# Sums over 1024 columns on GpSimd, and two combining operations on VectorE, done in two halves

**Profile.** How to read it: one execution, slowest core, us unless ns; L and a number is a source line. 1 busy time by engine, 2 the same in 40 slices (tenths; PEclk the granted TensorE clock), 3 DMA queues, 4 the chain that set the end, 5 groups by cost and what they waited for, 6 DMA issues and landing times.

```text
span 2309.6 us, 74184 instructions
## 1 busy us (share of the span) xinstructions
PE 2129.9 (92%) x29954; PEld 1736.6 (75%) x29954; DVE 1648.2 (71%) x6587; ACT 1432.4 (62%) x2403; POOL 1130.7 (49%) x969
## 2 busy tenths in 40 slices
PE   2899999999999999999999999999999999999995
PEld 0777877787877787877777777787877777877873
DVE  4676777776777786777776777776777776777762
ACT  3566676665666665666656676666666656676652
POOL 4454446554446554446544446554446554446330
PEclk9899999999999999999999999999999999999997
DMA  4543454543454543454543454543454543454511
GB/s 123 119 112 87 103 120 97 129 109 93 102 123 100 122 120 81 103 122 93 129 107 93 99 121 99 129 109 85 108 124 95 129 102 90 107 119 101 120 39 47
DMA packets 244991, 243.24 MB, mean 105 GB/s; under 512 B 156282, under 2 KB 224042, under 8 KB 232234
## 3 DMA queue, kind: packets, MB, share of 16 engines
q1 hardware_dynamic: 238506, 221.70, 41.4%
q0 software_dynamic: 6144, 16.79, 2.6%
HBM read 137.66 MB, written 100.68 MB: 103 GB/s over the span
## 4 chain that ended last, share of the span: by engine, by line
PE 62%; DVE 16%; POOL 14%; issue 6%; ACT 0%; DMA 0%; POOLq 0%; SPq 0%; DVEq 0%; ACTq 0%
PE ps L836 18%; PE ps L855 15%; PE ps L848 7%; PE ps L923 6%; POOL rows L460 6%; PE ps L909 5%; PE ps L947 5%; DVE rq L758 3%; POOL h L495 3%; POOL rq L490 3%; PE ps L969 2%; PE ps L897 2%; DVE bn L673 2%; DVE rq L738 2%; DVE rows L682 2%
## 5 line engine op out<-in xcount | busy, mean ns | idle before, releaser
L490 POOL TENSOR_TENSOR rq<-rq,mx 128x512 f32<-128x512 f32 x512 | 551.8, 1093 | 723.0 <-DVE mx L758 719.3
L923 PE MATMUL ps<-ks,qs 96*128 96x128 bf16 x2048 | 501.1, 282 | 56.1 <-DVE mx L758 56.1
L758 DVE CUSTOM_DVE_ANT_0 rq<-ps,rq 128x128 f32<-128x128 f32 x2048 | 463.2, 283 | 91.4 <-PE ps L836 91.0
L511 ACT ACTIVATE rk<-ps 128x512 f32<-128x512 f32 x832 | 482.1, 631 | 52.0 <-PE ps L909 31.3
L836 PE MATMUL ps<-ident,rk 128*128 128x128 f32 x2048 | 508.1, 298 | 0.0
L836 PEld LDWEIGHTS ps<-ident,rk 128*128 128x128 f32 x2048 | 300.4, 147 | 49.8 <-issue 19.6
L836 PE MATMUL ps<-ident,rq 128*128 128x128 f32 x2048 | 317.8, 282 | 1.0 <-ACT rk L511 0.8
L923 PEld LDWEIGHTS ps<-ks,qs 96*128 96x128 bf16 x2048 | 240.1, 117 | 93.2 <-DVE mx L758 63.4
L511 ACT ACTIVATE parts<-ps 128x512 bf16<-128x512 f32 x256 | 148.8, 594 | 243.8 <-DVE ps L715 139.0
L568 ACT ACTIVATE rq<-rq 128x1024 f32<-128x1024 f32 x256 | 270.1, 1055 | 47.0 <-POOL rq L490 47.0
L836 PEld LDWEIGHTS ps<-ident,rq 128*128 128x128 f32 x2048 | 254.1, 148 | 48.9 <-issue 40.5
(11 more groups left out here) (82 smaller groups left out, 3790.8 us busy)
## 6 DMA issues: line engine op xcount, KB each, us to landing
o_dram<-xrk SPq DMA_DIRECT2D x128, 256.0 KB, 4.8
k_dram<-parts SPq DMA_DIRECT2D x64, 384.0 KB, 2.8
ks<-k_dram SPq DMA_DIRECT2D x64, 384.0 KB, 5.5
q_dram<-parts SPq DMA_DIRECT2D x64, 384.0 KB, 6.7
qs<-q_dram SPq DMA_DIRECT2D x64, 384.0 KB, 5.2
ks<-k_dram SPq DMA_DIRECT2D x64, 256.0 KB, 7.0
qs<-q_dram SPq DMA_DIRECT2D x64, 256.0 KB, 6.3
orel<-o_dram SPq DMA_DIRECT2D x128, 128.0 KB, 2.6
```

What stands on the lines that cost most here:

```text
L490: gps.tensor_tensor(part, part, mx[:, GB * u:GB * (u + 1)].unsqueeze(2).broadcast_to([P, GB, S]), ALU.subtract).then_inc(centred, 1)
L511: return nc.scalar.activation(dst, src, ACT.Copy)
L758: ins = vec.tensor_tensor_reduce(out=rq3[:, n, :], in0=ps[bank][:, b * S:(b + 1) * S], in1=rq3[:, n, :], scale=1.0, scalar=LOWEST, op0=ALU ...
L923: mm(dst, qs4[g % 2][0:KR, u, :, b], ks4[g % 2][0:KR, u, :, b], start=True, stop=False)
```

**Old kernel.**

- time, median of 3 runs: 2312.12 us (2310.61 to 2315.81)
- the profiled execution: its time / its span: 2311.46 us / 2309.6 us
- mean granted TensorE clock: 0.973
- TensorE matmul busy: 2129.9 us (92%)
- VectorE busy: 1648.2 us (71%)
- ScalarE busy: 1432.4 us (62%)
- GpSimd busy: 1130.7 us (49%)
- chain that ended last, by engine: PE 62%, DVE 16%, POOL 14%, issue 6%

**Reference program.**

```python
x = word_emb[input_ids] + pos_emb[:S] + type_emb[token_type_ids]
h = layernorm(x) * gamma + beta                       # eps 1e-12

n = layernorm(h)                                      # no scale, no shift
q, k, v = heads(n @ Wq), heads(n @ Wk), heads(n @ Wv)
logits = (q k^T + q.a_k[l,m] + k.a_q[l,m] + a_q.a_k) / sqrt(16)   # a_* : relative positions
attn = softmax(logits)
h2 = h + attn @ v + einsum('bhlm,lmd->bhld', attn, a_v)

m = layernorm(h2)
prev = m shifted by one token
xr, xk = mix(mu_r, m, prev), mix(mu_k, m, prev)
out = h2 + sigmoid(xr @ Wr) * (square(relu(xk @ Wk)) @ Wv)
```

**Change tried.** Position sum, gamma product, beta sum and residual sum on GpSimd each become two instructions of two sequences (512 columns) each; so do the sum and the product of the combining step on VectorE. Semaphores count halves, and the step that reads the tile waits for the half, or the row, that it reads.

```diff
             def position(g):
-                gps.tensor_tensor(rows3, rows3, pos0[:, :].unsqueeze(1).broadcast_to([P, GB, D]), ALU.add)\
-                   .then_inc(pos_added, 1)
+                for i in range(2):
+                    part = rows3[:, 2 * i:2 * i + 2, :]
+                    gps.tensor_tensor(part, part, pos0[:, :].unsqueeze(1).broadcast_to([P, 2, D]), ALU.add)\
+                       .then_inc(pos_added, 1)
             def gamma_(g):
-                pool.wait_ge(normed[0], GB * (g + 1))
...
+                for i in range(2):
+                    pool.wait_ge(normed[0], GB * g + 2 * i + 2)
+                    gps.tensor_tensor(h3[:, 2 * i:2 * i + 2, :], rows3[:, 2 * i:2 * i + 2, :],
+                                      gam[:, :].unsqueeze(1).broadcast_to([P, 2, D]), ALU.mult).then_inc(scaled, 1)
             def beta_(g):
...
+                for i in range(2):
+                    pool.wait_ge(scaled, 2 * g + i + 1)
+                    part = h3[:, 2 * i:2 * i + 2, :]
+                    gps.tensor_tensor(part, part, bet[:, :].unsqueeze(1).broadcast_to([P, 2, D]), ALU.add)\
+                       .then_inc(h_ready, 1)
             def residual(g):
-                pool.wait_ge(o_norm, g + 1)
-                gps.tensor_tensor(h2[:, :], h2[:, :], h[g % 3][:, :], ALU.add).then_inc(h2_ready, 1)
+                for i in range(2):
+                    half = slice(TOK * i, TOK * (i + 1))
+                    pool.wait_ge(o_norm, 2 * g + i + 1)
+                    gps.tensor_tensor(h2[:, half], h2[:, half], h[g % 3][:, half], ALU.add).then_inc(h2_ready, 1)
-            def statistics(kind, g, src):
+            def statistics(kind, g, src, made, each):
                 for b in range(GB):
+                    if b % each == 0:
+                        dve.wait_ge(made, GB // each * g + b // each + 1)
                     vec.bn_stats(bn[kind][:, 6 * b:6 * b + 6], src[:, b * D:(b + 1) * D]).then_inc(stats[kind], 1)
             def type_(g):
-                dve.wait_ge(pos_added, g + 1)
                 for b in range(GB):
+                    if b % 2 == 0:
+                        dve.wait_ge(pos_added, 2 * g + b // 2 + 1)
             def stats0(g):
-                dve.wait_ge(x_ready, GB * (g + 1))
-                statistics(0, g, rows)
+                statistics(0, g, rows, x_ready, 1)
             def stats1(g):
-                dve.wait_ge(h_ready, g + 1)
-                statistics(1, g, h[g % 3])
+                statistics(1, g, h[g % 3], h_ready, 2)
             def combine(g):
-                vec.tensor_tensor(h2[:, :].rearrange("p (b h d) -> p b h d", b=GB, d=HD), ot4[:, :, :, 0:HD],
-                                  orel[:, :].rearrange("p (d h b) -> p b h d", d=HD, b=GB), ALU.add)\
-                   .then_inc(o_sum, 1)
-                dve.wait_ge(o_sum, g + 1)
+                orel4 = orel[:, :].rearrange("p (d h b) -> p b h d", d=HD, b=GB)
+                for i in range(2):
+                    pair = slice(2 * i, 2 * i + 2)
+                    vec.tensor_tensor(h2[:, TOK * i:TOK * (i + 1)].rearrange("p (b h d) -> p b h d", b=2, d=HD),
+                                      ot4[:, pair, :, 0:HD], orel4[:, pair, :, :], ALU.add).then_inc(o_sum, 1)
                 dve.wait_ge(rden_ready, g + 1)
-                n3 = h2[:, :].rearrange("p (n d) -> p n d", d=HD)
-                vec.tensor_tensor(n3, n3, rden[:, :].unsqueeze(2).broadcast_to([P, HB, HD]), ALU.mult)\
-                   .then_inc(o_norm, 1)
+                for i in range(2):
+                    dve.wait_ge(o_sum, 2 * g + i + 1)
+                    n3 = h2[:, TOK * i:TOK * (i + 1)].rearrange("p (n d) -> p n d", d=HD)
+                    vec.tensor_tensor(n3, n3, rden[:, HB // 2 * i:HB // 2 * (i + 1)].unsqueeze(2).broadcast_to([P, HB // 2, HD]),
+                                      ALU.mult).then_inc(o_norm, 1)
             def stats2(g):
-                dve.wait_ge(h2_ready, g + 1)
-                statistics(2, g, h2)
+                statistics(2, g, h2, h2_ready, 2)
```

More of the change, by code:

```diff
@@ L413, in weigh_rel_out @@
                     if past(g):
-                        sp.wait_ge(o_sum, g)
+                        sp.wait_ge(o_sum, 2 * g)
                         apart(sp)
@@ L475, in gamma_ @@
                 if past(g, 3):
-                    pool.wait_ge(h2_ready, g - 2)
+                    pool.wait_ge(h2_ready, 2 * (g - 2))
                 h3 = h[g % 3][:, :].rearrange("p (b n) -> p b n", b=GB)
-                gps.tensor_tensor(h3, rows3, gam[:, :].unsqueeze(1).broadcast_to([P, GB, D]), ALU.mult).then_inc(scaled, 1)
+                for i in range(2):
+                    pool.wait_ge(normed[0], GB * g + 2 * i + 2)
+                    gps.tensor_tensor(h3[:, 2 * i:2 * i + 2, :], rows3[:, 2 * i:2 * i + 2, :],
+                                      gam[:, :].unsqueeze(1).broadcast_to([P, 2, D]), ALU.mult).then_inc(scaled, 1)
             def beta_(g):
-                pool.wait_ge(scaled, g + 1)
                 h3 = h[g % 3][:, :].rearrange("p (b n) -> p b n", b=GB)
-                gps.tensor_tensor(h3, h3, bet[:, :].unsqueeze(1).broadcast_to([P, GB, D]), ALU.add).then_inc(h_ready, 1)
+                for i in range(2):
[3 more added lines that the diff above has]
+                       .then_inc(h_ready, 1)
             def centre(g, u):
@@ L766, in turn_out @@
                 if q == 0 and past(g):
-                    dve.wait_ge(o_sum, g)
+                    dve.wait_ge(o_sum, 2 * g)
                 vec.tensor_copy(ot4[:, :, 4 * q:4 * q + 4, :],
```

**After the run.** Faster: a run takes 0.55% less time than it did.

| | before | after |
|---|---|---|
| time, median of 6 runs | 2311.41 us (2305.88 to 2315.81) | 2298.18 us (2297.57 to 2300.20) |
| ratio, 95% interval | | 0.9945 (0.9932 to 0.9958) |
| the profiled execution's span | 2309.6 us | 2296.5 us |
| granted TensorE clock, mean | 0.973 | 0.986 |
| TensorE busy / rest of the span | 2129.9 / 179.7 us | 2109.7 / 186.8 us |

The change takes 13.2 us off (0.55%). The ratios given here come with their intervals from the single executions of both kernels and can differ from the quotient of the medians by up to 0.0006. One of the four executions of the kernel with the residual sum alone in halves, further on, took 3932.77 us, for which nothing on record gives a reason: its ratio is that of the other three (2293.00 to 2295.36 us), its median of 2295.17 us that of all four.

A forecast was written before the change was run, and what follows sets the result against it. TensorE, busy 92% of the span, was taken as the bound, so only shortening its waits counts: 2312 - 19 (logits wait) - 2 (first group) = 2291 us. Predicted 2292 us, between 2283 and 2306 us.

The forecast's parts named there:

- That TensorE waits at the logits because VectorE waits for the residual sum: At the logits, TensorE waits 56.1 us over 31 groups because VectorE stands idle 60.5 us for GpSimd's residual sum.
- That VectorE is free 0.6 us sooner in each group: Behind the residual sum, two statistics (0.7 us) remain instead of four (1.4 us), less about 0.1 us for an extra start.
- That TensorE passes all of it on because its wait at the logits is the one wait that recurs in every group and can be changed: At the logits, TensorE's wait of 1.64 to 1.81 us passes on everything: 31 x 0.6 = 19 us.
- That the other splits hardly count in the steady state: In steady groups, the second norm's statistics waited for the beta sum only 3 times, 10.8 us in all.
- its extra work to be absorbed by VectorE's idle time: On VectorE, the split combining adds a little work ahead of 1.84 us of idleness, so it is absorbed.
- The sum: Whole kernel: 2312 - 19 (steady groups) - 2 (first group) = 2291 us.
- a forecast of 2 us: In the first group, position, gamma and beta sums overlap their readers by about a half each, gaining some 2 us.
- The way to the other side that the prediction named: Six extra instructions cost about 0.1 us apiece, 31 x 0.6 = 19 us, giving 2318 us; slower had chance 0.06.

**Why the prediction was right in its mechanism and about twice too large in its steady sum.**

**The main cause of the measured outcome.** VectorE no longer waits for GpSimd's whole residual sum before it starts the third norm's statistics, and so is back at the logits, for which TensorE waits, 0.51 us sooner in each group. With that one split alone the kernel took 2295.17 us against 2309.83 us (ratio 0.9931, interval 0.9913 to 0.9950), all of the gain of the whole change (2298.18 us against 2311.41 us, 0.9945, 0.9932 to 0.9958); with all the other splits and without that one it took 2317.65 us, slower than before (ratio 1.0029, interval 1.0015 to 1.0042).

**That TensorE waits at the logits because VectorE waits for the residual sum** held. It was VectorE's return to the logits, 4.13 us after the start of the residual sum before and 3.62 us after, that ended the wait; the wait fell from 1.66 to 1.20 us.

**That VectorE is free 0.6 us sooner in each group** was a little high: 0.51 us. Two statistics less behind the sum are worth 0.66 us, near the 0.7 us set down for them. But the last statistics start 2.54 us after the start of the residual sum where they started at 2.39 us, so 0.15 us goes to the second instruction where 0.1 us was set down: 0.66 - 0.15 = 0.51.

**That TensorE passes all of it on because its wait at the logits is the one wait that recurs in every group and can be changed** is the step that failed: of the 0.51 us an undisturbed group (the shortest distance from one residual sum to the next that keeps coming back) kept 0.33 us. Ten microseconds further on TensorE waits a second time for VectorE, for the rows of the third norm. Before, that wait hid in a total of 31.5 us over 12 times, most of it one wait of 17.7 us at the start of the kernel; where it came in the steady state it was 1.25 us, and in the other groups slower matmuls filled it. With the whole change it was 1.40 us, so of the 0.46 us by which the first wait fell the second took back 0.15 us. With it, the group's time is set not by the first wait but by all that VectorE does, or waits for, between the residual sum and those rows: their start came 0.36 us sooner. And there the position sum stands, one of the other splits. A third wait of TensorE for VectorE, 0.6 us at the relative-position products in nearly every group, stayed as it was and took nothing.

**That the other splits hardly count in the steady state** failed for the same reason. They cost 0.2 us in every group: with the residual sum alone in halves an undisturbed group took 68.3 us, with everything in halves 68.5 us, and with everything but the residual sum 69.0 us against 68.8 us before. About half of it is the position sum. Its halves take 0.14 us longer on GpSimd, GpSimd's next subtraction starts as much later, and VectorE's token-type operation is held up until that subtraction is over. With the position sum whole again TensorE's second wait fell from 1.40 to 1.23 us and an undisturbed group took 68.4 us. For the last 0.07 us or so the trace points to the combining in halves, ahead of the residual sum: the prediction held its extra work to be absorbed by VectorE's idle time, and VectorE does absorb it, but a gather on GpSimd that lies beside it takes 1.74 us instead of 1.69 us, and the residual sum stands behind that gather. That is argued and not shown: the combining wasn't tried by itself.

**The sum.** 28 steady groups took 8.4 us less (28 x 0.33 = 9.2 by the undisturbed group, the rest is fluctuation), where 28 x 0.6 = 17 of the 19 us forecast for 31 groups belong to them. The first residual sum began 1.7 us sooner (149.7 for 151.4 us), against a forecast of 2 us; but in the kernel with the residual sum alone in halves it began at 148.1 us, with nothing changed ahead of it, so that this figure isn't firm. The end of the kernel, from the 29th residual sum on and with the last three groups in it, took 2.9 us less (214.9 for 217.8 us). 8.4 + 1.7 + 2.9 = 13.0 us, which is the 13.1 us between the two profiled executions. The time, 2298.18 us, lies 6 us above the 2292 us that were forecast, and within the range of 2283 to 2306 us.

**The way to the other side that the prediction named**, six more instructions at 0.1 us each on engines for which TensorE waits elsewhere, was the right mechanism, at a third of its size: the five besides the residual's cost 0.2 us a group together. Its time doesn't follow from its own terms: 19 us given back on 2291 us make 2310 us, not 2318 us.

**What looked like the cause and wasn't.** TensorE's busy time fell by 20.2 us and its mean granted clock rose from 0.973 to 0.986, because there was a stretch at 1.2 GHz in or behind the wait at the logits in 3 steady groups instead of 18. The time doesn't hang on it: before, two groups, one with and one without such a stretch, both took 68.80 us, with TensorE busy 66.47 us in the one and 65.22 us in the other. And with the kernel before, its wait filled with four repeated transposes, the clock was 0.986 and the undisturbed group still 68.8 us; the whole took 2318.63 us, 8.8 us more than before, partly in longer waits for "issue", and why is open. TensorE's extra 1.25 us in a slow stretch only fills the second wait. The Trainium skill's page "TensorE: Matmul & The Clock Gate" (The HAM clock gate) says that the array's clock depends on how busy the engine has been; the rows agree, since 18 groups had a slow stretch where the wait was mostly 1.66 us and 3 had one where it was mostly 1.20 us. From that rule a rise of the clock could have been forecast, and with it a gain; the clock rose, and the rows say that here it gave no time back.

**What to carry to other kernels.**

Split the one operation that an engine waits for, not all of its kind: the second instruction of the position sum cost 0.14 us on GpSimd, and an undisturbed group took 68.3 us with the one useful split alone and 68.5 us with all of them. When a wait of the bottleneck engine is shortened, look for its next wait on the same other engine: if there is one, the time goes by everything that engine does up to there. And when TensorE's busy time falls with the same matmuls, look at its clock first: here 15 fewer slow stretches made 18.8 of the 20.2 us, and no gain, as TensorE waited for VectorE soon after.

**What the runs showed of the hardware.**

VectorE is held up by GpSimd more than the diff lets one think. The first of the four token-type operations took 1.16 us, the others 0.39 us from start to start; it ended 0.28 us behind the end of the GpSimd subtraction that had started just ahead of it. In the whole change, where the subtraction came 0.37 us sooner, it again ended 0.28 us behind it. From the kernel before:

```profile
782.36 1.04 POOL L490 TENSOR_TENSOR rq<-rq,mx 128x512 f32<-128x512 f32 x1
...
782.52 1.16 DVE L694 SCALAR_TENSOR_TENSOR rows<-dtype_,tyf,rows 128x256 f32<-128x256 f32 x1
```

The Trainium skill's page "SBUF — State Buffer" (SBUF: two separate sides) says that VectorE and GpSimd share a pair of ports, that one instruction holds it for its whole length, and that a VectorE operation with two inputs in SBUF contends when GpSimd reads SBUF. The token-type operation has two such inputs, and its 1.16 us agree.

A cost of overlap that hardly shows in the time: since the gamma product starts when two rows of the first norm are done, it runs beside VectorE's operation on the last row, and that one took 1.38 us where it took 0.41 us before. The first three kept their 0.41 us. So the mean of the four rose from 408 to 643 ns, 30 of VectorE's 40.6 us of added busy time. It is 0.97 us a group, of which at most the 0.1 us that the combining, gamma and beta cost together reached the group's time. The row in the kernel after, then the means before and after (busy us, mean ns, idle before):

```profile
800.94 1.32 POOL L481 TENSOR_TENSOR hid<-rows,gam 128x512 f32<-128x512 f32 x1 [0.92 <-DVE rows L694]
801.02 1.38 DVE L694 TENSOR_SCALAR rows<-rows,mv,rstd 128x256 f32<-128x256 f32 x1
```

```profile
L682 DVE TENSOR_SCALAR rows<-rows,mv,rstd 128x256 f32<-128x256 f32 x128 | 44.2, 408 | 50.6 <-POOL rstd L449 50.6
```

```profile
L694 DVE TENSOR_SCALAR rows<-rows,mv,rstd 128x256 f32<-128x256 f32 x128 | 74.3, 643 | 50.6 <-POOL rstd L449 50.6
```
